# A four-network graph kernel: each close joined with the sources of the next pass, edge records laid out by partition, another order in the gated pass, and part of the convolutions' row weighting given to ScalarE

### What does this kernel compute?

```python
# L0, three layers: relation products, attention, fusion
ht = jnp.einsum('nd,rdo->nro', h, W_rel[l])             # 16 relations
h_rel = segment_sum(ht[src, etype], dst) + h @ W_loop[l] + b_rel[l]
z = (h @ W_gat[l]).reshape(n, H, DH)
...                                                      # softmax over the edges of a node
hc = jnp.concatenate([h_rel, h_gat], axis=1) @ W_fuse + b_fuse
if l == 0: hc = hc * sigmoid(concat(hc, avg) @ W_gate + b_gate)
h = relu(hc)
# L1: a gated sum over edges
h = relu(_ln(x @ W1 + b1, g1, bt1))
w = sigmoid(relu(concat(h[row], h[col]) @ We1 + be1) @ We2 + be2)
aggr = segment_sum(w * h[row], col)
gate = sigmoid(concat(h, aggr) @ Wg + bg)
out = _ln(gate * aggr + (1.0 - gate) * h, g2, bt2)
# L2: attention with 16 edge features, then layer norm and elu
# L3: two transformer convolutions with 128 features of each edge (q, k, v, skip)
```

### What does the change do?

Every close stage and the source stage behind it become one stage: `relational_turn` (for layers 1 and 2 with the close of the layer before; for layer 0 sources alone), `relational_to_gated`, `gated_to_attention`, `attention_to_conv` and `conv_to_conv`; `conv_close` stays alone at the end. Inside them the steps are software pipelined: work of the next step of 7 bins stands between the parts of the current one, loops are unrolled, and copies of node tiles into a scratch tile and out of it are gone (TensorE turns `g.x`, `g.h` and `g.acc` in place). The sums are cleared by the step instead of all at once. The last close stores its result step by step. In the gated pass, PE makes the sums first, the transposed one-hot tile has two buffers, the sums have four half banks, and work is spread over superblocks o, n, f, b (one behind, current, one and two ahead). A record's slot moves from row `tile * 128 + partition` to row `partition * 880 + tile`; the slot number takes three more small VectorE operations in each chunk of the rank stage. In the fold stage ScalarE copies two of the fields. In the convolutions VectorE weighs 5 of 8 tiles of rows and ScalarE weighs 3, one operation for each tile and head.

```diff
+ACT_TILES = 3
...
+def relational_turn(g, layer):
...
+                            r = half * 8 + q * 4
+                            ins = pe.matmul(g.bank[2 + half][:, q * 512:(q + 1) * 512], curT[t % 2][:, j, :],
+                                            w_rel[:, r:r + 4, :].rearrange("p r c -> p (r c)"), start=True, stop=True)
+                        ins.then_inc(rel_made, 1)
+
+                for slot in range(NB):
+                    ahead(0, slot)
+                for t in range(NSTEPS):
+                    for j in range(NB):
+                        typed_rows(t, j)
+                        if t + 1 < NSTEPS:
+                            ahead(t + 1, j)
...
+                def ahead(n, slot):
+                    bins = slice(bin_at(n, 0), bin_at(n, NB))
+                    if slot == 0 and close:
+                        z = g.acc[:, bins, D:D + ZW].rearrange("p b (h z) -> p b h z", h=HEADS)
+                        c.link(v.tensor_scalar(denom[:, :, :], z[:, :, :, DH], 1e-16, None, ALU.add))
+                        c.link(v.reciprocal(denom[:, :, :], denom[:, :, :]))
+                        hold(v, flipped, FLIPS * (n - 1) + 2)
+                        c.link(v.tensor_tensor(heads_of(gat[:, :, :]), z[:, :, :, 0:DH],
+                                               denom[:, :, :].unsqueeze(3).to_broadcast([P, NB, HEADS, DH]), ALU.mult))
+                        v.tensor_tensor(gat[:, :, :], gat[:, :, :], over_bins(b_gat), ALU.add).then_inc(gat_ready, 1)
+                    if slot == 1 and close:
+                        v.wait_ge(fuse_made, n + 1)
+                        v.tensor_tensor(hc[:, :, :], bank_tiles(g, 1), over_bins(b_fuse), ALU.add).then_inc(hc_kept, 1)
+                        v.wait_ge(hc_kept, n + 1)
...
-                def step(t):
-                    d = Chain(v, chain, t * PER + 1)
-                    hold(v, flipped, F * t)
-                    v.tensor_scalar(rel[:, :, :], g.acc[:, bins_of(t), 0:D], 1.0, None, ALU.mult
-                                    ).then_inc(tile_ready, 1)
-                    attended(v, d, g, t, gat, denom)
-                    v.tensor_tensor(gat[:, :, :], gat[:, :, :], over_bins(b_gat), ALU.add).then_inc(tile_ready, 1)
-                    v.wait_ge(made, M * t + 1)
-                    v.tensor_tensor(hc[:, :, :], bank_tiles(g, 1), over_bins(b_fuse), ALU.add
-                                    ).then_inc(hc_kept, 1)
-                    v.wait_ge(hc_kept, t + 1)
-                    if gated:
-                        v.wait_ge(made, M * t + 2)
-                        v.tensor_tensor(rel[:, :, :], bank_tiles(g, 2), over_bins(b_gate), ALU.add
-                                        ).then_inc(gate_in, 1)
...
-                        d.link(v.scalar_tensor_tensor(hc[:, :, :], hc[:, :, :], 0.0, g.x[:, bins_of(t), :],
-                                                      ALU.max, ALU.add))
-                        normalise(v, d, hc, square, stat, variance_ready, deviation_ready, t + 1)
-                        d.link(v.tensor_scalar(g.x[:, bins_of(t), :], hc[:, :, :], 1.0, None, ALU.mult))
-                    else:
-                        d.link(v.tensor_scalar(g.h[:, bins_of(t), :], hc[:, :, :], 0.0, None, ALU.max))
-                    d.end(PER)
...
+
+                def old_nodes(t):
+                    v.wait_ge(fuse_made, t + 1)
+                    v.tensor_tensor(hc[:, :, :], bank_tiles(g, 1), over_bins(b_fuse), ALU.add).then_inc(hc_kept, 1)
+                    v.wait_ge(hc_kept, t + 1)
+                    v.wait_ge(x_in, 32)
+                    c.link(v.scalar_tensor_tensor(hc[:, :, :], hc[:, :, :], 0.0, g.x[:, bin_range(t), :],
+                                                  ALU.max, ALU.add))
+                    centre(v, c, hc, square, old_stat, old_variance)
+
+                def keep_nodes(t):
+                    rescale(v, c, hc, g.x[:, bin_range(t), :], old_stat, old_deviation, t + 1).then_inc(x_ready, 1)
+                    sums = plain_sums(g)[:, bin_range(t), :].rearrange("p b c -> p (b c)")
+                    c.link(v.memset(sums, 0.0))
+
...
+                for i in range(NSTEPS + 1):
+                    if i < NSTEPS:
+                        attention(i)
+                    if i:
+                        projected(i - 1)
+                    if i < NSTEPS:
+                        old_nodes(i)
+                    if i:
+                        hidden(i - 1)
+                    if i < NSTEPS:
+                        keep_nodes(i)
+                    if i:
+                        end_rows(i - 1)
...
+                    if i < NSTEPS:
+                        attention(i)
+                    if 1 <= i <= NSTEPS:
+                        added(i - 1)
+                    if i < NSTEPS:
+                        bent(i)
+                    if 1 <= i <= NSTEPS:
+                        keep_nodes(i - 1)
+                    if i >= 2:
+                        s.take(v, c, i - 2)
...
+                    act.wait_ge(weight_kept, u + 1)
+                    for tile in range(ST - ACT_TILES, ST):
+                        for head in range(HEADS):
+                            part = zrows(s)[:, tile, head, 0:DH]
+                            ins = act.activation(part, part, ACT.Copy, scale=zrows(s)[:, tile, head, DH:HZ])
+                    ins.then_inc(rows_scaled, 1)
                     scale_sums(w, load_bins(act, g, u, 0, 1)[0])
...
-                    zr = zrows(s)[:, :, :, 0:DH]
-                    v.tensor_tensor(zr, zr, weight_t.unsqueeze(3).to_broadcast([P, ST, HEADS, DH]), ALU.mult
-                                    ).then_inc(rows_weighted, 1)
+                    tiles = ST - ACT_TILES
+                    zr = zrows(s)[:, 0:tiles, :, 0:DH]
+                    v.tensor_tensor(zr, zr, weight_t[:, 0:tiles, :].unsqueeze(3).to_broadcast([P, tiles, HEADS, DH]),
+                                    ALU.mult).then_inc(rows_weighted, 1)
...
-        flippedT = p.buffer("onehotT", (P, ST, P))
+        flippedT = [p.buffer(f"onehotT{s}", (P, ST, P)) for s in range(2)]
...
+        sum_b = [g.bank[3][:, at:at + D] for at in (0, D, 512, 512 + D)]
+        rec = g.rec.rearrange("(p t) r -> p t r", p=P)
+
+        def turns_of(engine, step):
+
+            for i in range(-2, NSUPER + 1):
+                step(*[u if 0 <= u < NSUPER else None for u in (i - 1, i, i + 1, i + 2)])
...
-                def step(n, o, more=True):
-                    if n:
-                        spread(n, load_bins(pe, g, number(n)))
-                    if o:
-                        sum_group(o, 0)
-                        sum_group(o, 1)
-                    if n:
+                def step(o, n, f, b):
+                    if f is not None:
+                        bins = load_bins(pe, g, f)
+                    if o is not None:
+                        for k in range(GPS):
+                            sum_group(o, k)
+                    if n is not None:
                         turn_rel(n)
-                    if o:
+                    if f is not None:
+                        spread(f, bins)
+                    if n is not None:
+                        make_angle(n)
+                    if o is not None:
                         flip_features(o)
...
+                def step(o, n, f, b):
+                    if o is not None:
+                        weigh(o)
+                        bins = load_bins(v, g, o)
+                    if n is not None:
+                        find_rel(n)
+                        add_dst(n)
+                        weigh_ends(n)
+                        sum_ends(n)
+                    if b is not None:
+                        onehot_ahead(b)
+                    if o is not None:
                         take(o, 0, bins)
...
-                        v.tensor_tensor(slots[s][:, 0:T], rank[:, 0:T], twins[:, 0:T], ALU.add).then_inc(found_taken, 1)
+                        c.link(v.tensor_tensor(slot_i[:, 0:T], rank[:, 0:T], twins[:, 0:T], ALU.add))
+                        c.link(v.tensor_scalar(tile_i[:, 0:T], slot_i[:, 0:T], 7, None, ALU.arith_shift_right))
+                        c.link(v.scalar_tensor_tensor(within[:, 0:T], tile_i[:, 0:T], -float(P), slot_i[:, 0:T],
+                                                      ALU.mult, ALU.add))
+                        v.scalar_tensor_tensor(slots[s][:, 0:T], within[:, 0:T], float(NTILES), tile_i[:, 0:T],
+                                               ALU.mult, ALU.add).then_inc(found_taken, 1)
...
-            rv = rec.rearrange("(t p) r -> p t r", p=P)
...
+            rv = rec.rearrange("(p t) r -> p t r", p=P)
...
+                        act.activation(places[:, at], r[:, :, PLACE], ACT.Copy)
+                        act.activation(rel_t[:, at], r[:, :, WEIGHT], ACT.Copy).then_inc(copied, 1)
...
-                        v.tensor_scalar(places[:, at], r[:, :, PLACE], 1.0, None, ALU.mult)
```

(216 more changed lines are left out.)

1165 lines of the change are left out of this document (568 added, 597 removed).

### What did one profiled run look like?

One profiled execution on the slowest core, in us unless ns is written; L12 is line 12 of the kernel. 1 busy time (PEld: TensorE's weight loads), 2 busy tenths in 40 slices (PEclk: granted clock), 3 DMA queues, 4 the chain that ended last, 5 costly groups with the idle time before them and its releaser, 6 DMA issues. The chain is left out here.

```text
span 12326.2 us, 169288 instructions
## 1 busy us (share of the span) xinstructions
PE 8220.5 (67%) x50988; PEld 6605.6 (54%) x50988; DVE 9081.5 (74%) x15379; ACT 3431.0 (28%) x7929; POOL 6770.4 (55%) x7047
## 2 busy tenths in 40 slices
PE   3555067887678876788745778437773587858874
PEld 3444035665446654466634666425552577757774
DVE  8666547987469884589865777558887688858886
ACT  0111033333233332333312555313332111101111
POOL 2777106775037770277713777317773377727773
PEclk8555588887788887888866888757776789969996
DMA  4333674444464444644433888502222477747775
GB/s 188 108 110 108 142 305 140 107 108 81 171 226 107 108 105 134 262 107 108 107 40 123 267 269 268 130 26 56 55 56 26 146 262 265 262 111 263 262 264 134
DMA packets 825743, 1884.52 MB, mean 153 GB/s; under 512 B 378601, under 2 KB 437430, under 8 KB 785512
## 3 DMA queue, kind: packets, MB, share of 16 engines
q0 software_dynamic: 306624, 795.04, 26.0%
q1 hardware_dynamic: 518312, 1079.56, 24.5%
HBM read 1284.84 MB, written 589.18 MB: 152 GB/s over the span
## 5 line engine op out<-in xcount | busy, mean ns | idle before, releaser
L974 POOL DMA_INDIRECT h<-table,edges_ring x3552 | 3360.3, 946 | 1135.1 <-issue 1034.8
L974 POOL DMA_INDIRECT edges_rows<-table,edges_ring x1944 | 1859.4, 956 | 599.7 <-issue 578.1
L1149 PE MATMUL bank<-h,edges_onehot 128*128 128x260 f32 (+1 forms) x5312 | 1579.1, 457 | 176.4 <-DVE h L1306 130.2
L1149 PEld LDWEIGHTS bank<-h,edges_onehot 128*128 128x128 f32 x5312 | 1176.6, 253 | 470.1 <-DVE h L1306 234.7
L2434 POOL DMA_INDIRECT rec<-dst,slots x782 | 842.1, 1077 | 433.0 <-issue 414.4
L1260 DVE TENSOR_TENSOR_SCAN bank<-edges_fresh,edges_top,bank 4x1024 f32<-4x1024 bf16 x440 | 1026.2, 2332 | 3.3 <-PE bank L1124 3.3
L1267 DVE TENSOR_TENSOR_SCAN edges_top<-edges_fresh,bank 4x1024 f32<-4x1024 bf16 x440 | 995.0, 2261 | 0.8 <-issue 0.5
L1124 PE MATMUL bank<-ident,edges_score 128*4 128x128 f32 x3520 | 645.3, 345 | 485.4 <-DVE edges_score L1300 484.0
L962 POOL COPY edges_ring<-rel_idx 128x64 uint32<-128x64 uint32 (+1 forms) x42 | 10.3, 244 | 1611.9 <-POOLq L155 1611.8
L974 POOL DMA_INDIRECT acc<-table,edges_ring x664 | 682.4, 1028 | 247.5 <-issue 184.9
L1488 PE MATMUL bank<-edges_w_e,edge_score 128*128 128x128 f32 x3520 | 787.2, 311 | 0.0
(11 more groups left out here) (416 smaller groups left out, 19111.7 us busy)
## 6 DMA issues: line engine op xcount, KB each, us to landing
table<-x SPq DMA_DIRECT2D x154, 1040.0 KB, 8.0
edge_score<-edge_feat SPq DMA_DIRECT2D x220, 512.0 KB
edges_onehot<-onehot_d SPq DMA_DIRECT2D x220, 512.0 KB, 3.7
table<-h SPq DMA_DIRECT2D x77, 1040.0 KB, 7.9
table<-source_typed_rows SPq DMA_DIRECT2D x63, 1040.0 KB, 8.1
h<-table,edges_ring POOLq DMA_INDIRECT x3552
onehot_d<-edges_onehot SPq DMA_DIRECT2D x110, 512.0 KB, 3.6
flip_d<-edges_onehotT SPq DMA_DIRECT2D x110, 512.0 KB
```

Of the source, the lines that this page charges most:

```text
L974: pool.indirect_dma_start(out=rows[r][:, j, :], out_offset=None, in_=table, in_offset=bass.IndirectOffsetOnAxis(ap=ring[:, s * ST + j:s * ...
L1149: ins = pe.matmul(sum_b[k % 3], onehot[s][:, j, :], rows[s][:, j, A0:W], start=j == k * GT, stop=j == (k + 1) * GT - 1)
```

### What were the times without the change?

| | |
|---|---|
| time, median of three runs | 12328.44 us |
| profiled execution: its own time, its span | 12328.02 us, 12326.2 us |
| VectorE (DVE) busy | 9081.5 us (74%) |
| TensorE (PE) busy | 8220.5 us (67%) |
| GpSimd (POOL) busy | 6770.4 us (55%) |
| ScalarE (ACT) busy | 3431.0 us (28%) |
| mean rate of DMA | 153 GB/s |

### Did it help?

New time over old: 0.9496, so faster.

The changed kernel takes 11708.2 us (median of three, 11701.6 to 11709.5) against 12328.4 us: a ratio of 0.9496 with a 95% interval of 0.9474 to 0.9517, 620 us less. Faster was right; the forecast of 11440 us was 268 us too low, and the time lies outside its range.

What follows compares the result with a forecast made beforehand. GpSimd's gathers bound edge stages; between them closes and sources run step by step, no engine full. Terms of 805, 60 and 50 us sum to 915, or 11413 us; with some given back for fills and in-order engines 11440, range 11310 to 11600.

Steps and rivals of the forecast that it cites:

- The prediction's first statement: Whole kernel: nearly the whole gain was expected between the edge stages, where no engine is full.
- the joins and the first source stage: Stages between and behind the edge stages, with the first source stage (35 us): claimed to lose 805 us together.
- Behind layers 0 and 1: Joins behind these layers: pipelined, PE becomes the limit; about 345 us behind layer 0; 150 and 145 us off.
- before and behind the gated pass: Join before: copies gone, from 410 to about 250 us, less 155; join behind (445 us): less about 170.
- between the convolutions and at the final close: Join between the two convolutions and the last close: claimed to lose 45 and 30 us.
- The join before the convolutions: Join ahead of the convolutions, where DVE is fuller: claimed to lose 75 us.
- The gated pass: Gated pass, 860 gathers in 1140 us against 855 in 1060: deeper pipelining recovers most of the difference, 60 us.
- The rank stage: Rank stage: three more operations a chunk hide behind the scatter; no loss counted.
- The fold stage: Fold stage: DVE waits 36.4 us for records in 170 us; longer pieces remove the wait, 50 us.
- The convolutions: Convolutions: ScalarE's 12 operations cost 3.7 us a superblock against about 8 us idle; GpSimd sets the pace, nothing counted.
- The prediction's way to a slower kernel: Convolutions: ScalarE's late operations cost 5 us in each of 220 superblocks, 1100 us, ending about 12540 us; slower 0.02.

### Why was the prediction right or wrong?

**What made the kernel faster.** The main cause is that each close and the source stage behind it became one pipelined stage. With the joined stages alone the kernel took 11715.5 us, 7 us more than with the whole change. The seven stages between and behind the edge stages shrank from 2144.6 to 1579.1 us in sum, and the first source stage from 315.1 to 280.9. VectorE's busy time in the seven fell only from 1129 to 1009 us and TensorE's from 1007 to 898, so the larger part is time in which engines had waited for one another. For the two joins between the layers of the first network the overlap itself is shown: with the same work put in series inside them they rose from 360 and 322 us to 457 and 393 us, and the kernel took 11883.0 us. That is 168 of the 228 us that they had won. In the other joins overlap, saved copies and the missing barrier were not tried apart. In the kernel before, about 15 us lay between the last operation of a close and the first of the source stage in four of the six joins (3214.9 to 3229.9 us behind layer 0), 10.7 us of them the clearing of the sums. The prediction's first statement, that nearly the whole gain lies between the edge stages, was right.

**The step that failed: what a joined stage still takes.** The prediction gave the joins and the first source stage 805 us; they brought 599.7. Behind layers 0 and 1 it took off 150 and 145 us, and 129.8 and 98.6 were measured; before and behind the gated pass 155 and 170 us, against 112.8 and 94.8; between the convolutions and at the final close 45 and 30, against 34.9 and 12.2. It read a stage's length as the time in which GpSimd stands idle and put against it the work of the fullest engine. Two things were missing, and some idle times were misread.

First, not all of that idle time is a join. Behind its last gather each edge stage ran on for another 32 to 70 us in the kernel before, and has 41 to 70 us after: behind layer 0 the drain is 40.1 us before and 40.6 after. The join there was forecast to leave 345 us of idle time. It left 411.8: 40.6 of drain, 360.3 of join, 10.9 until the first index copy. During the drain the DMA engines were not idle. The row of the DMA engines' share, from 2916 to 3008 us of the kernel after (tenths, 2.3 us each), with GpSimd's last gather ending at 2967.4 us:

```profile
DMA  9989899999998999989887888888887000000000
```

They are still 0.7 to 0.8 busy for some 20 us after the last gather and then stop; the other 20 us are left to the engines' work on the last superblocks. By the Trainium skill, Perfetto Trace Analysis, section DMA Instruction — SWDGE (GPSIMD), the profiled end of a DMA that GpSimd issues is the end of descriptor generation and not of the data's movement; this trace agrees.

Second, the fullest engine's work is not the stage's length while a hand-over stands in its order. In the join behind the gated pass 170 us were forecast and 94.8 measured. There VectorE asks for a product 7.2 us too early in each of seven steps. With its scores moved behind other work the stage fell from 264.4 to 219.4 us. In the join behind layer 0 TensorE is busy for 281 of 360 us; the forecast, less drain and start, had left 294, which is TensorE nearly without a gap. The join before the convolutions, forecast at 75 us, gave 82.4; VectorE was busy for 203 of its 289 us before and for 184 of 206 after, so there its work was a fair measure.

The idle times taken from GpSimd's stops and starts were off as well. Behind layer 0 it stands idle for 541 us and not 495. Behind the gated pass it is 394 us and not 445: the stop at 7830 us is a stall inside the pass, and the last gather ends at 7879. Between the convolutions it is 209 us and not 130.

**The gated pass: 60 us forecast, 10 measured.** The prediction laid its slower pace on a shallow pipeline, and a deeper one did not change the pace. GpSimd's busy time told of it already: 876 us for 860 gathers against 797 us for 855 in an attention pass, and it is 875 us for 864 after. Eighty gathers take 106 to 110 us in both kernels and 101 us in an attention pass. Of 880 gathers 139 take more than 1.1 us before and 114 after. They are seldom the first of a superblock (1 and 8 of them), the one ahead of which GpSimd waits for a free buffer; what stretches them was not tried. The rest of the change in this pass is one stall near its end. Before, ScalarE waits there for the store of its single transposed tile. The waits of the kernel before, 7815 to 7880 us (total, times, longest):

```profile
POOL acc L974 <- PE bank L1866: 39.2, 2, 36.6
ACT edges_onehotT L1899 <- DMA flip_d<-edges_onehotT: 36.7, 1, 36.7
```

And of the kernel after, 7350 to 7530 us:

```profile
ACT edge_score L2107 <- PE bank L2053: 61.6, 13, 36.9
PEld bank L2053 <- issue: 41.6, 11, 33.3
```

GpSimd no longer stops, and a stall as long comes in the drain: the gathers are 45.8 us shorter and the drain 35.7 us longer. The wait moved. Beside it stands, in each of the two kernels, one store whose issue holds SyncE's queue for 33 us, where the stores right behind it take 0.3 to 0.5 us:

```profile
7817.91 33.33 SPq L1783 DMA_DIRECT2D edge_feat<-edge_score  x1
```

```profile
7452.85 33.63 SPq L1986 DMA_DIRECT2D onehot_d<-edges_onehot  x1
```

The stores issued behind it come late, which fits that a second buffer for the transposed tile moved the stall and did not remove it. Why this issue takes so long is open.

**The rank stage: nothing forecast, 40 us lost.** "Three more operations hide behind the scatter" failed. With the records in their old rows and the new operations kept, the scatters took 1119.7 us, as in the changed kernel, against 1080.2 before. GpSimd is busy or issuing all the time there, and the slots of a chunk are ready 10.3 us before its first scatter, so it does not wait for them. It is the scatters that became longer: eleven of them take 15.6 us and not 15.0, in nearly every chunk. What stretches them beside VectorE's added operations is open.

**The fold stage: 50 us forecast, 39.8 measured.** The mechanism was right and its size was not. Loads of one record each (94426 packets for 31.5 MB) became long ones (6132 packets for 36.7 MB), and VectorE's wait for records shrank from 35.9 us in 170 to 19.7 us in 160, but did not go; VectorE's product and reduction, 1.48 us each a chunk, are now the bulk of the stage. With old rows and the other changes kept the stage took 192.6 us, so the long pieces are worth 24 us; the other 15 us come with the two field copies given to ScalarE and the unrolled loop. The Trainium skill, DMA: Bandwidth & Descriptors, section Specifications, gives 512 bytes as the least transfer at line rate; a record has 336 bytes, and the stage's rate went from 185 to 229 GB/s, so the trace agrees in direction.

**The convolutions: nothing forecast, nothing measured.** ScalarE's twelve operations a superblock cost 307 ns each (311 had been taken) and fitted into its idle time. The prediction's way to a slower kernel, in which they come late and cost 5 us a superblock, did not come.

In sum: 205 us were missed in the joins and the first source stage, 50 in the gated pass, 40 in the rank stage and 10 in the fold, 305 us together. The sum of 915 us exceeded the 620 measured by 295; the stores behind the final close, which stand in none of these terms, gave 9 us back.

### What carries over to other kernels?

When two stages are to be overlapped, cut the time between them into drain, stage and start before anything is taken off, since a deeper pipeline inside the stage shortens only the middle part. Then go through the fullest engine's order and look for operands that it has itself released a moment ago: here such a place cost 45 us in one stage, and moving one call took it back. Where two passes differ in pace, compare first the busy time of the engine that sets it: in the gated pass the difference stood there already, and more buffers elsewhere did not bring it back. Such busy time need not be the engine's own affair: in the rank stage it grew with three small operations of another engine.

### What did the runs show that was not expected?

GpSimd's busy time changed with VectorE's work: three VectorE operations of 0.2 us made eleven scatters 0.6 us longer, with no idle time that names VectorE and with the slots ready 10.3 us ahead. The stretched scatters take 1.05 and 1.54 us, where most take 0.96.

Toward the end of an edge stage the DMA engines are nearly full while they move little: from 2950 to 3002 us of the kernel before, a share of 1.0 at 81 GB/s, against 0.41 at 107 GB/s from 1950 to 2900 us. After the change it is 0.95 at 80 GB/s just before the last gather. Why packets take longer there was not tried.

With the typed products interleaved the granted clock of the turn behind layer 0 was 0.90 of full speed, and 0.84 in series. Its levels are 1.2 and 2.4 GHz, so it spent more of its time on the upper one, and the same 1078 matmuls count 281 us of busy time and not 314.
